# Scores and folded keys of a decoder kernel: 64 moving columns in place of 128

## What was changed

`kT` loses its padding, the score matmuls write four blocks of 64 columns side by side, and the key fold moves only the 64 key columns of `kvT` and writes 64-column blocks. The copies out of the two banks follow the new layout.

```diff
-    kT = a.cut(KV, P)
+    kT = a.cut(KV, KEYS)
...
             for j in range(QUAD):
-                last = pe.matmul(scorebank[:, tile_cols(j)], qT[i % 2][:, j, :], kT[:, i // TILES, :],
+                last = pe.matmul(scorebank[:, j * KEYS:(j + 1) * KEYS], qT[i % 2][:, j, :], kT[:, i // TILES, :],
                                  start=True, stop=True)
...
-                act.activation(kT[:, :, 0:KEYS], kturn[:, 0:KV * KEYS].rearrange("p (g k) -> p g k", g=KV), ACT.Copy,
+                act.activation(kT[:, :, :], kturn[:, 0:KV * KEYS].rearrange("p (g k) -> p g k", g=KV), ACT.Copy,
...
-                last = dve.scalar_tensor_tensor(cells[s][:, j, :], scorebank[:, j * P:j * P + KEYS],
+                last = dve.scalar_tensor_tensor(cells[s][:, j, :], scorebank[:, j * KEYS:(j + 1) * KEYS],
...
-        dve.memset(kT[:, :, KEYS:P], 0.0)
...
-                last = pe.matmul(self.foldbank[:, tile_cols(2 * j + c)], w[:, j, 0, tile_cols(c)],
-                                 kvT[:, 2 * (p % 2) + j, :], start=True, stop=True)
+                last = pe.matmul(self.foldbank[:, (2 * j + c) * KEYS:(2 * j + c + 1) * KEYS], w[:, j, 0, tile_cols(c)],
+                                 kvT[:, 2 * (p % 2) + j, 0:KEYS], start=True, stop=True)
...
-                       self.foldbank[:, :].rearrange("p (h c k) -> p h c k", h=2, c=DC)[:, :, :, 0:KEYS], ACT.Copy,
+                       self.foldbank[:, 0:2 * DC * KEYS].rearrange("p (h c k) -> p h c k", h=2, c=DC), ACT.Copy,
```

## The computation

```python
# x: (4, 256, 256); ctx_2048: (4, 64, 256)
def _L0_xattn_ref(...):            # 16 heads of 128, 4 key/value heads
    q = rmsnorm((x @ Wq + bq) by head, qn_w)
    k = rmsnorm((ctx @ Wk + bk) by head, kn_w)
    scores = einsum('bhsd,bhed->bhse', q, k) * HD ** -0.5 + mask      # 64 keys
    return (softmax(scores) @ v) by token @ Wo

def _L1_xattn_ref(...):            # 16 heads of 128
    scores = einsum('bqhd,bkhd->bhqk', (x @ Wq) * HD ** -0.5, ctx @ Wk)   # 64 keys
    return (softmax(scores) @ (ctx @ Wv)) by token @ Wo
```

## The kernel as it stood

| | before |
|---|---|
| median of three runs (lowest to highest) | 294.83 us (293.84 to 296.19) |
| the profiled execution: its own time | 293.13 us |
| its span on the slowest core (all cores) | 291.1 us (284.2 to 291.1) |
| granted clock of TensorE, mean of a core | 0.93 to 0.964 |
| PE busy | 246.0 us, 84% of the span |
| PEld (weight loads) busy | 191.7 us, 66% |
| VectorE, ScalarE, GpSimd busy | 156.9, 110.6, 79.0 us |

### Profiler output for the unedited kernel

The page is one execution under the profiler, slowest core; times in us unless marked ns, Lnnn a source line. Parts: engine busy times, 40 slices in busy tenths (PEclk is TensorE's granted clock), DMA queues, the critical chain, the costliest instruction groups (busy, mean ns, idle before and its releaser), DMA issues.

```text
span 291.1 us, 4138 instructions; the slowest of 8 cores (284.2 to 291.1 us)
## 1 busy us (share of the span) xinstructions
PE 246.0 (84%) x1456; PEld 191.7 (66%) x1456; DVE 156.9 (54%) x388; ACT 110.6 (38%) x387; POOL 79.0 (27%) x50
## 2 busy tenths in 40 slices
PE   7796989999999588999687888689748776799993
PEld 3475979999966367887345654448437525689992
DVE  0568377565667534666445972497992234431132
ACT  2444335545443325988323773400501152310100
POOL 1263365455154232222030000368042100000000
PEclk9999999999999856999989999959969599799999
DMA  6999975424224006900032002650793079500000
GB/s 168 250 326 220 328 279 177 144 75 144 74 72 144 3 0 165 303 3 1 0 144 75 0 2 72 178 218 0 220 402 138 0 229 301 229 0 2 1 2 19
DMA packets 11205, 37.19 MB, mean 128 GB/s; under 512 B 2000, under 2 KB 2896, under 8 KB 11056
## 3 DMA queue, kind: packets, MB, share of 16 engines
q1 hardware_dynamic: 11184, 36.92, 39.5%
HBM read 36.78 MB, written 0.13 MB: 127 GB/s over the span
## 4 chain that ended last, share of the span: by engine, by line
PE 44%; DVE 18%; issue 17%; SPq 7%; ACT 5%; DMA 5%; POOL 4%; POOLq 0%; ACTq 0%; DVEq 0%
PE bank L710 5%; DMA ring<-in_sa_qk 5%; PE bank L381 4%; DVE area_a L1298 3%; PE bank L438 3%; PE bank L726 2%; POOL area_a L1467 2%; PE bank L1346 2%; PE bank L390 2%; PE bank L743 2%; PE bank L427 2%; DVE area_a L1304 2%; PE bank L718 2%; SPq L116 1%; ACT area_b L1053 1%
## 5 line engine op out<-in xcount | busy, mean ns | idle before, releaser
L200 POOL TENSOR_TENSOR split<-ring,split 128x1024 fp32r<-128x1024 f32 x18 | 42.8, 2376 | 49.6 <-DVE split L195 49.6
L283 POOL TENSOR_TENSOR rstd<-vareps,minus_half 128x1 f32<-128x1 f32 x8 | 4.5, 568 | 105.3 <-DVE vareps L264 105.3
L381 PE MATMUL bank<-xs,split 128*128 128x256 f32 x168 | 24.8, 297 | 1.3 <-issue 1.3
L502 ACT ACTIVATE area_a<-bank,area_a 128x128 f32<-128x128 f32 (+1 forms) x32 | 13.2, 419 | 27.7 <-DVE area_a L537 27.7
L381 PEld LDWEIGHTS bank<-xs,split 128*128 128x128 f32 x168 | 21.9, 190 | 2.3 <-issue 1.6
L195 DVE CAST split<-ring 128x1024 fp32r<-128x1024 f32 x18 | 15.0, 836 | 5.3 <-DMA ring<-in_sa_qk 4.7
L710 PE MATMUL bank<-split,xs 128*128 128x512 f32 x48 | 16.1, 481 | 1.5 <-DVE xs L870 1.5
L1686 DVE TENSOR_TENSOR area_c<-area_c,bank 128x512 f32<-128x512 f32 x6 | 4.1, 690 | 21.7 <-PE bank L1611 21.7
L898 POOL TENSOR_TENSOR area_b<-area_b,minus_half 128x4 f32<-128x4 f32 x8 | 8.1, 1010 | 27.6 <-DVE area_b L846 27.6
L438 PEld LDWEIGHTS bank<-split,sa_zs 128*128 128x128 f32 x96 | 12.8, 190 | 3.9 <-DVE sa_zs L557 1.8
L438 PE MATMUL bank<-split,sa_zs 128*128 128x256 f32 x96 | 14.5, 287 | 0.9 <-DVE sa_zs L557 0.9
(11 more groups left out here) (226 smaller groups left out, 590.5 us busy)
## 6 DMA issues: line engine op xcount, KB each, us to landing
area_a<-in_ex_w SPq DMA_DIRECT2D x1, 5376.0 KB, 20.5
ring<-in_fa_wqo SPq DMA_DIRECT2D x8, 512.0 KB, 6.1
area_b<-in_ex_w SPq DMA_DIRECT2D x1, 3840.0 KB, 15.5
ring<-in_sa_qk SPq DMA_DIRECT2D x7, 512.0 KB, 12.8
ring<-in_sa_wv SPq DMA_DIRECT2D x4, 512.0 KB, 13.7
ring<-in_sa_wo SPq DMA_DIRECT2D x4, 512.0 KB, 12.9
ring<-in_ca_wq SPq DMA_DIRECT2D x4, 512.0 KB, 3.3
ring<-in_ca_wo SPq DMA_DIRECT2D x4, 512.0 KB, 3.3
```

The costliest lines, as they stand in the source:

```text
L200: pool.tensor_tensor(self.slots[s][:, 1, :], self.ring.weights(name, index, SLOT), self.slots[s][:, 0, :], ALU.subtract).then_inc(self.lo_ ...
L381: last = pe.matmul(dst, w[:, k, s, r, c, :], xs[:, m, c, :], start=first, stop=end)
L502: act.activation(probs[s][:, rows[t]], score[:, rows[t]], ACT.Exp, bias=negmax[s][:, t:t + 1], accum_out=rowsum[s][:, t:t + 1]).then_inc(e ...
```

## On the chip

Change in run time: +1.3%.

| | before | after |
|---|---|---|
| median of five runs (lowest to highest) | 294.61 us (293.84 to 296.19) | 299.5 us (296.64 to 301.31) |
| ratio, 95% interval | | 1.0131 (1.0086 to 1.0175) |
| the profiled execution: its own time | 293.13 us | 297.54 us |
| its span on the slowest core (all cores) | 291.1 us (284.2 to 291.1) | 295.5 us (288.3 to 295.5) |
| granted clock, mean of a core | 0.93 to 0.964 | 0.903 to 0.949 |

The kernel became 1.3% slower. Half of the columns of 128 instructions are gone, and PE is not less busy.

The account below looks back on a forecast made before the run. TensorE was taken to bound the kernel where the change acts, paced by weight loads rather than columns. From 294.8 us, 0.3 us for group tails came off and nothing for the memset: 294.5 us, between 291.0 and 296.6.

Parts of the forecast that it names:

- The load paces both, and at 64 columns it still will: Score and router matmuls: weight loads of 190 and 192 ns, not moving columns, set the pace; halving columns leaves it.
- The sum, 294.8 - 0.3 us: Whole kernel: only the tails of groups gain, 0.3 us; memset gives nothing, copies move as many elements; 294.5 us.
- The 0.3 us for the tails of groups: Last matmul of a group: at most half of 0.11 us saved at about six places where somebody waits, 0.3 us.
- The way to slower: Granted clock rises later, array less filled: one 3.8 us unit at half clock, 298.6 us; slower by over 1%, chance 0.1.
- read only as a price: Key fold group at 230.17, 1.71 us: used in the faster case for slightly larger savings at half clock, 289.7 us.
- The memset and the copies: The dropped 0.27 us VectorE memset gains nothing; copies of scores and folded keys move as many elements as before.

## Looking back

### Why the prediction was wrong

The change let TensorE move 64 columns instead of 128 in 64 score instructions and in the 64 instructions that multiply Wq with the keys ahead of time (the key fold). The forecast was no change, 294.5 us within 291.0 to 296.6; the kernel took 299.5 us, and 1.0131 times the time before (1.0086 to 1.0175).

**The main cause: TensorE's granted clock comes back later.** The last of the eight groups of the key fold stands behind the output projection of the differential stage, where the clock has fallen to half (1.2 GHz) after waits and is about to return to 2.4 GHz. On two cores alike up to there, half clock ended at 227.5 us with 128 columns and at 231.0 us with 64, PE being busy without a gap in both; four matmuls of 512 columns behind the group took 3.31 us instead of 1.98, the clock fell once more at 237.8 us, and from the output projection to the experts a core took 25.6 us instead of 22.4. With only this one group narrowed, everything else as before, the kernel took 1.0107 of the time before (1.0045 to 1.0168), and that distance was 25.3 to 26.4 us on seven of eight cores; with only this group wide again the changed kernel took 1.0029 (0.9978 to 1.0079). The Trainium skill, TensorE: Matmul & The Clock Gate, Part 1, says it in general: "the default state is throttled, and activity releases the throttle". The traces agree as far as they go: with columns taken out of this one group, 10.2 instead of 6.8 us at 0.50. Why the clock comes back just then isn't shown.

**The second part: the same in the context stage, on some cores.** With the scores alone narrowed the kernel took 1.0059 and 1.0069 of the time before in two measurements, both intervals above 1. A core whose clock fell 0.85 to 1.3 us after the stage began stayed at half clock for 10.2 us with 128 columns (4 of 4), mostly 13.7 with 64 (5 of 6) and 17.1 with 32 (1), and the stage then took it 47.8 to 48.1, 49.3 to 49.7 and 51.4 us. The slowest core came later in both measurements (294.3 and 294.0 against 292.4 us on average), and the time is that of the slowest; the mean core hardly in the first (289.2 against 289.1), by 1.1 us in the second. With the fold alone narrowed the kernel took 1.0066 and the mean core was 2.6 us later. Fold and scores alone thus add up to about the 1.31% measured, with some 0.5% of uncertainty on each. That all of the scores' share arises this way isn't proved: the cores that show it are few, and on one of them the late part of the kernel was longer as well.

**"The load paces both, and at 64 columns it still will": right that columns do not.** A unit of the context stage (one tile, four heads) takes 3.82 us at full clock with 128 and 64 columns and 3.81 with 32; the group of eight score instructions shrank from 0.89 to 0.84 and 0.80 us, and the next group gave that back. No run changed the loads themselves. That they are what paces the scores is supported by rows of the kernel before. The first two give count, busy us and mean ns of the loads of weights with 64 and with 32 columns, where those of 128 take 190 ns; the third, a timeline of core 5, shows four fp32 transposes, whose loads take 139 ns:

```profile
L652 PEld LDWEIGHTS bank<-ring,ctxT 128*64 128x64 f32 x8 | 0.9, 136 | 1.7 <-issue 1.7
L1009 PEld LDWEIGHTS bank<-area_b 128*32 128x32 f32 x64 | 1.5, 109 | 2.5 <-ACT area_b L1061 2.2 <-issue 0.3
...
103.75 0.46 PE L675 MATMUL bank<-ident,area_a 64*128 64x64 f32 x4
```

The four take 0.46 us, where four router matmuls take 0.63 with half of the moving columns, so no fixed price of an fp32 instruction sets the pace of the latter. The Trainium skill, same page, section LDWEIGHTS (loading the stationary operand), makes the load's time depend on the columns of the weights and not on their rows; from its formula the estimate for 128 columns is 128 / 1.2 = 107 ns. The trace agrees in the difference, (190 - 109) / 96 = 0.84 ns for a column, and with a score instruction every 0.10 to 0.11 us however many columns move; a load's own record is longer than the estimate.

**The sum, 294.8 - 0.3 us: wrong.** This is the step that failed. It priced only what the instructions take and left the clock as it was, a term put at nothing without a reason; the term measures 3.2 us on nearly every core in the late part alone. The 0.3 us for the tails of groups was too much: at full clock the whole context stage became 0.05 us shorter. The error was the step from "the columns do not set the pace" to "taking them away changes nothing".

**The way to slower: named, but misplaced and underrated.** The forecast did say that the clock might rise later because the array is less filled, at 298.6 us, and gave slower by over 1% a chance of 0.1. It put this in the context stage, one unit of 3.8 us at half clock; that its figure comes near the measured time is luck. On the mean core most of the loss came from the fold, where a row of the trace before showed the last group at half clock (1.71 us instead of 1.09). That row was read only as a price; on that core the clock returned 1.5 us after the group's end.

**The memset and the copies: right.** Without the memset and with the scores' bank packed, the context stage takes 44.36 to 44.38 us on cores at full clock, beside 44.41 to 44.44. The fold's bank and copies were as before in the kernel with the one narrow group, and it had the loss.

### What to carry to other kernels

Ahead of narrowing a matmul, ask two things: does the load or the moving side set its pace (look for a line with fewer columns and the same loads), and does it run at half clock, shortly ahead of the clock's return. If the load sets the pace, narrowing gains next to nothing, and just ahead of a return padding columns can be worth more than they cost: here eight padded instructions, about 0.1 us, were worth 3.2 us on nearly every core. Compare cores whose granted clock is alike at the start of a stage, distance by distance; the span of the slowest core mixes the effect with where the clock happened to fall.

### What was not expected of the hardware

- TensorE stayed at half clock although the profile shows it busy without a gap: 2.00 us of each 2.00 from 222 to 230 us on core 6 of the changed kernel, and 4.00 of each 4.00 from 110 to 118 us on core 2 of the kernel with 32-column scores. In neither did the busy share of PE tell when the clock would return.
- Eight instructions with half of their columns decided it, both ways, while the same cut in the other 56 fold instructions showed no loss: with those narrow and the last eight wide (and the scores narrow too) the kernel was at 1.0029, no more than the scores alone.
- The late return was followed by another fall: half clock again from 237.8 to 241.3 us on core 6 of the changed kernel, where core 5 of before had full clock from 227.5 to 244.6 us.
